# Gate fold of an attention projection held in PSUM banks, and the last context stores in the following block

## The diff under test

The fold goes through score banks of PSUM that no longer hold scores in the last pair. The gate row of a batch element is copied to bank 2; products of weights and gate are written to banks 0 and 1 in turn, and the high and low parts are taken from there. The gated bias is built in bank 0. The second batch element's gate is copied to bank 2 for its part of the bias and for the in-place product of the raw weights. TensorE's early projection matmuls, which reuse those banks, wait for the end of the fold. The last pair's context is no longer stored at the end of attention; the next block issues these four stores first, then the first load of shared weights, and then waits for the stores.

```diff
-        wg = h2[:, 0:2].rearrange("p a r n -> p (a r) n")
...
-                    eng.wait_ge(s_fold, 3 * KT + KT)
+                    eng.wait_ge(s_fold, 3 * KT + 2)
...
             first_ct(PAIRS - 1)
-            eng.wait_ge(s_cn, PAIRS + 1)
-            store_ctx(PAIRS - 1)
...
-            eng.wait_ge(s_fold, 3 * KT)
+            eng.wait_ge(s_fold, 3 * KT + 2 + KT)
+            eng.wait_ge(s_bias, 8)
...
+                folded, gate = ps_s[0:2], ps_s[2]
                 eng.wait_ge(s_wp, 16)
                 eng.wait_ge(s_ga, 16 * B)
-                for k in range(KT):
-                    eng.tensor_tensor(wg[:, k], wp_raw[:, k], ga[:, 0], ALU.mult).then_inc(s_fold, 1)
-                for k in range(KT):
-                    eng.wait_ge(s_fold, k + 1)
-                    eng.tensor_copy(wp_h[:, k], wg[:, k]).then_inc(s_fold, 1)
-                for k in range(KT):
-                    eng.wait_ge(s_fold, KT + k + 1)
-                    eng.tensor_tensor(wp_l[:, k], wg[:, k], wp_h[:, k].bitcast(F32), ALU.subtract).then_inc(s_fold, 1)
+                eng.tensor_copy(gate[:], ga[:, 0]).then_inc(s_fold, 1)
+                for k0 in range(0, KT, 2):
+                    for k in (k0, k0 + 1):
+                        eng.wait_ge(s_fold, 3 * k0 + 1)
+                        eng.tensor_tensor(folded[k % 2][:], wp_raw[:, k], gate[:], ALU.mult).then_inc(s_fold, 1)
+                    for k in (k0, k0 + 1):
+                        eng.wait_ge(s_fold, 3 * k0 + (k - k0) + 2)
+                        eng.tensor_copy(wp_h[:, k], folded[k % 2][:]).then_inc(s_fold, 1)
+                    for k in (k0, k0 + 1):
+                        eng.wait_ge(s_fold, 3 * k0 + (k - k0) + 4)
+                        eng.tensor_tensor(wp_l[:, k], folded[k % 2][:], wp_h[:, k].bitcast(F32), ALU.subtract)\
+                            .then_inc(s_fold, 1)
                 eng.memset(sel[:].bitcast(F32), 0.0).then_inc(s_bias, 1)
                 eng.wait_ge(s_bp, 16)
-                for b in range(B):
-                    rows = slice(2 * HN * b, 2 * HN * (b + 1))
-                    eng.tensor_tensor(bias_g[rows], bias_in[rows], ga[rows, b], ALU.mult).then_inc(s_bias, 1)
+                eng.wait_ge(s_fold, 3 * KT + 1)
+                bias_g = folded[0]
+                rows = [slice(2 * HN * b, 2 * HN * (b + 1)) for b in range(B)]
+                eng.tensor_tensor(bias_g[rows[0]], bias_in[rows[0]], gate[rows[0]], ALU.mult).then_inc(s_bias, 1)
+                eng.wait_ge(s_bias, 2)
+                eng.tensor_copy(gate[:], ga[:, 1]).then_inc(s_fold, 1)
+                eng.wait_ge(s_fold, 3 * KT + 2)
+                eng.tensor_tensor(bias_g[rows[1]], bias_in[rows[1]], gate[rows[1]], ALU.mult).then_inc(s_bias, 1)
                 for k in range(KT):
-                    eng.tensor_tensor(wp_raw[:, k], wp_raw[:, k], ga[:, 1], ALU.mult).then_inc(s_fold, 1)
+                    eng.tensor_tensor(wp_raw[:, k], wp_raw[:, k], gate[:], ALU.mult).then_inc(s_fold, 1)
...
+            for g in range(2 * (S // HALF)):
+                cols = slice(g // 2 * HALF, (g // 2 + 1) * HALF)
+                eng.dma_start(ctx_t[HN * (PAIRS - 1):HN * PAIRS, g % 2, cols], late["cnorm"][HN * g:HN * (g + 1), :])\
+                    .then_inc(s_ctx, 16)
+            load_shared(0)
             eng.wait_ge(s_ctx, 16 * 2 * (S // HALF) * PAIRS)
-            load_shared(0)
             for r in range(2):
                 load_ct(1, r)
```

More of the change, by code:

```diff
@@ L605, in attention @@
         ct, ct_h, ct_l, x1, h2 = late["ct"], late["ct_h"], late["ct_l"], late["x1"], late["h2"]
-        wg = h2[:, 0:2].rearrange("p a r n -> p (a r) n")
         ga = h2[:, 2]
-        bias_in, bias_g = (late["h2t"][:, n].rearrange("p k n -> p (k n)") for n in range(2))
+        bias_in = late["h2t"][:, 0].rearrange("p k n -> p (k n)")
+        late["cnorm"] = cnorm
         bp, sel = late["bp"], late["sel"]
@@ L1019, in fold @@
                 eng.wait_ge(s_bias, 3)
-                eng.tensor_copy(bias_in.bitcast(F32R), bias_g).then_inc(s_bias, 1)
+                eng.tensor_copy(bias_in.bitcast(F32R), bias_g[:]).then_inc(s_bias, 1)
                 for b in range(B):
```

## What the kernel has to compute

```python
mod = (_silu(c) @ wmod).reshape(2, 6, 1, 512)
sa, ca, ga, sb, cb, gb = (mod[:, n] for n in range(6))
ga = (2 * (ga >= 0) - 1) * jnp.maximum(jnp.abs(ga), 0.25)
h = _layernorm(x) * (1 + ca) + sa                  # x: 2 x 1024 x 512
# 16 heads of 32: attn = softmax(q k / sqrt(32)); ctx = attn v
x = x + ga * (ctx @ Wproj.T + bproj)
h = _layernorm(x) * (1 + cb) + sb
x = x + gb * moe_and_shared_ffn(h)                 # 32 experts, top 4
```

## Where the time went without the edit

| | before |
|---|---|
| median of 3 runs, us | 1328.24 (1326.18 to 1328.42) |
| profiled execution, us; its span | 1326.75; 1325.0 |
| TensorE busy, share of span | 93% |
| VectorE busy, share of span | 58% |
| GpSimd addition `acc<-probs`, mean over the kernel | 2409 ns |
| end of the last matmuls of the sums | 669.2 us |
| first matmul of the next block, and idle time before it | 688.31 us, 12.3 us |
| granted TensorE clock, 556 to 632 / 676 to 690 / 690 to 697 us | 1.00 / 0.66 / 0.50 |

### Profiler output for the unedited kernel

The page is one execution under the profiler, slowest core; times in us unless marked ns, Lnnn a source line. Parts: engine busy times, 40 slices in busy tenths (PEclk is TensorE's granted clock), DMA queues, the critical chain, the costliest instruction groups (busy, mean ns, idle before and its releaser), DMA issues. The chain is left out here.

```text
span 1325.0 us, 17369 instructions
## 1 busy us (share of the span) xinstructions
PE 1232.1 (93%) x6120; PEld 763.5 (58%) x6120; DVE 772.0 (58%) x1376; ACT 546.0 (41%) x925; POOL 532.7 (40%) x341
## 2 busy tenths in 40 slices
PE   4988999999999999999848999979999999995986
PEld 2774555555555555554227888866666565664774
DVE  6527666666666666667856877762222422324897
ACT  2520555555555555556614545432222222221432
POOL 2131466666666666557710353550000000025771
PEclk7995999999999999999977999999999999998998
DMA  7613223333332332223034583539878798827550
GB/s 259 225 47 82 57 66 73 74 73 73 73 73 66 74 73 65 65 66 119 18 103 136 197 265 115 175 128 387 321 298 322 274 378 331 330 111 260 173 172 32
DMA packets 79470, 206.40 MB, mean 156 GB/s; under 512 B 22902, under 2 KB 31734, under 8 KB 74520
## 3 DMA queue, kind: packets, MB, share of 16 engines
q1 hardware_dynamic: 68760, 195.80, 44.8%
q0 software_dynamic: 10624, 9.50, 2.5%
HBM read 163.71 MB, written 41.16 MB: 155 GB/s over the span
## 5 line engine op out<-in xcount | busy, mean ns | idle before, releaser
L767 POOL TENSOR_TENSOR acc<-probs 128x1024 f32<-128x1024 f32 x126 | 301.0, 2409 | 188.5 <-PE ps_o L861 185.4
L976 DVE TENSOR_REDUCE mx<-ps_s 128x1 f32<-128x512 f32 x512 | 317.3, 684 | 88.9 <-PE ps_s L813 87.5
L951 ACT ACTIVATE probs<-ps_t 128x512 f32<-128x512 f32 x512 | 271.1, 599 | 145.9 <-PE ps_t L831 126.2
L813 PE MATMUL ps_s<-stack 96*128 96x512 f32 x512 | 220.3, 453 | 5.6 <-issue 4.0
L831 PE MATMUL ps_t<-stack 98*128 98x512 f32 x512 | 206.5, 414 | 3.1 <-ACT probs L951 3.1
L813 PEld LDWEIGHTS ps_s<-stack 96*128 96x128 f32 x512 | 98.0, 196 | 102.6 <-DVE mx L976 62.4
L831 PEld LDWEIGHTS ps_t<-stack 98*128 98x128 f32 x512 | 96.3, 190 | 69.8 <-ACT probs L951 41.3
L842 PE MATMUL ps_o<-probs,v_all 128*32 128x512 f32 x1024 | 136.4, 605 | 0.0
L1443 POOL MEMSET e_gu<- 128x4096 f32 x1 | 3.5, 3522 | 274.2 <-PE ps_b L1566 274.2
L1726 ACT ACTIVATE gu_h<-gu 128x512 fp32r<-128x512 f32 x44 | 27.8, 632 | 171.9 <-DVE gu L1996 171.9
L1430 POOL DMA_INDIRECT xe_d<-h,slot_i x64 | 73.4, 1147 | 58.9 <-DVE slot_i L1860 41.8
(11 more groups left out here) (240 smaller groups left out, 2053.5 us busy)
## 6 DMA issues: line engine op xcount, KB each, us to landing
e_gu<-in_wgu SPq DMA_DIRECT2D x16, 2816.0 KB, 10.3
ws_raw<-in_wsh SPq DMA_DIRECT2D x44, 768.0 KB
stack<-part SPq DMA_DIRECT2D x184, 128.0 KB, 2.3
e_da<-in_wd_a SPq DMA_DIRECT2D x16, 1024.0 KB, 6.0
e_db<-in_wd_b SPq DMA_DIRECT2D x16, 384.0 KB, 7.5
x_sb<-in_x SPq DMA_DIRECT2D x16, 256.0 KB, 4.2
wm<-in_wmod SPq DMA_DIRECT2D x4, 1024.0 KB, 7.2
xe_d<-zero SPq DMA_DIRECT2D x16, 256.0 KB, 9.0
```

The source lines that it names most:

```text
L767: eng.tensor_tensor(acc[:, hd, :], old, new, ALU.add).then_inc(s_add[hd], 1)
L813: eng.matmul(bank(what), stack[0:STACK, u % SLOTS3, hd, qt * P:(qt + 1) * P], stack[0:STACK, u % SLOTS3, 2 + hd, cc * HALF:(cc + 1) * HALF ...
L951: eng.activation(probs[:, (QT * u + kt) % RING, hd, cc * HALF:(cc + 1) * HALF], ps_t[tile % BANKS][:], ACT.Exp, scale=SCALE).then_inc(s_ex, 1)
L976: eng.tensor_reduce(mx[:, u % 2, at, cc:cc + 1], bank(("S", u, m)), AX.X, ALU.max)\
```

## Timing with the edit

New time over old: 0.9889, so faster.

| | before | after |
|---|---|---|
| median, us | 1327.7 (1326.2 to 1328.4) | 1312.9 (1310.8 to 1314.5) |
| ratio, 95% interval | | 0.9889 [0.9872, 0.9906] |
| profiled execution, us; its span | 1326.75; 1325.0 | 1313.53; 1311.8 |
| VectorE busy, us | 772.0 | 758.3 |
| TensorE busy, us | 1232.1 | 1232.2 |

The kernel became 14.8 us faster (12 to 17 by the interval); the two profiled spans differ by 13.2 us. TensorE does the same work; what it lost is idle time around the end of attention: 9.3 us ahead of the next block's first matmul, and 2.5 us ahead of the early projection matmuls, which before waited from 669.2 to 671.7.

What follows compares the result with a forecast made beforehand. VectorE's fold bounds the last pair, then GpSimd's additions: 11 us from earlier normalising plus 1.5 us for block boundary and clock, 12.5 us off 1328.2, predicting 1315.7 us, range 1311.5 to 1320.5.

Steps and rivals of the forecast that it cites:

- The fold's length: VectorE's gate fold, last pair: 20 large operations at 0.69 us, about 4 us small ones, ending near 654 instead of 670.
- One reading behind this: VectorE: an operation of nearly the same shape that reads PSUM averages 692 ns amid the same GpSimd additions.
- The next limit: End of attention: GpSimd normalises only after its last addition, near 664 instead of 675, which gives 11 us.
- The size of the relief for GpSimd: GpSimd beside the fold: three pairs of additions shorten by perhaps 0.5 us each with less VectorE traffic.
- The block boundary: Next block's start: no wait for 1.72 us of store issues; with a better TensorE clock, 1.5 us together.
- The cap: Block boundary: the landing of the context tile, at 693.25 before, limits stores and clock together to 1.5 us.
- The step of the sum that failed: the clock: TensorE at the block boundary: shorter idle, clock better than 0.66; part of 1.5 us shared with the stores.
- The strongest way to slower: Fold gains nothing on the path, later stores delay the context tile by 1.7 us: 1330 us; slower given 0.03.

## Review

### Why the prediction was right

The main cause of the 14.8 us: the fold of the gate into the projection's weights took VectorE 33.7 us before (636.2 to 669.9) and takes 17.2 us now (636.7 to 653.9), and the reciprocal for the pair before last stands behind it in VectorE's program. That pair's normalisation, its stores, and the reciprocal of the last pair all follow. Padding the new fold by 16.1 us of copies inside PSUM put that reciprocal back to 669.8 and took the gain away down to the 2.5 us that the moved stores give. The other way round, moving just this reciprocal into the middle of the old fold gave 6.8 us with the fold's multiplications as slow as before. Of the 13.2 us between the two profiled spans, 11.7 are won up to the last normalisation (which ends at 673.21 instead of 684.93), 2.0 at the block boundary, and 0.5 are given back by the end.

**The fold's length.** The prediction took 20 large operations at the 692 ns of one that reads PSUM, and an end near 654. It ended at 653.9. The multiplication fell from 2436 to 692 ns, because one input and the output are now in PSUM, and GpSimd, which adds two SBUF operands at the same time, no longer meets it. The in-place product of the raw weights, with only an input in PSUM, fell from 1772 to 681 ns, while in the kernel before a subtraction of two SBUF operands took 684 ns when GpSimd was idle. The Trainium skill, "SBUF — State Buffer", section "Who interferes with whom", states that a VectorE instruction with two SBUF inputs contends with a GpSimd instruction that reads SBUF, and that one with at most one SBUF input outside the two-port modes does not. The trace agrees on both: 2436 against 692 ns on VectorE, and 2712 against 2397 ns for GpSimd's additions in the same stretch. The Trainium skill, "VectorE: DVE Perf Modes", section "The TRN2 errata", gives 691 ns for a float32 `tensor_tensor` of 512 columns. The trace agrees with 692.

One reading behind this was wrong and did no harm by luck. The prediction held that the operation that reads PSUM takes 692 ns amid GpSimd's additions. In the kernel before, none of its 32 executions overlaps an addition; here is one of them, between two pairs of additions:

```profile
504.15 4.73 POOL L767 TENSOR_TENSOR acc<-probs 128x1024 f32<-128x1024 f32 x2 [5.79 <-PE ps_o L861]
511.94 0.69 DVE L967 TENSOR_TENSOR part<-ps_s,part 128x512 fp32r<-128x512 f32 x1 [2.67 <-ACT part L924]
513.30 4.73 POOL L767 TENSOR_TENSOR acc<-probs 128x1024 f32<-128x1024 f32 x2 [3.18 <-PE ps_o L861]
```

So this row gave the price without company only. That the price holds in company is shown by the new fold: its four in-place products run from 647.14 to 649.62, inside this pair of additions, at 681 ns each:

```profile
646.10 4.73 POOL L765 TENSOR_TENSOR acc<-probs 128x1024 f32<-128x1024 f32 x2 [1.52 <-PE ps_o L859]
```

**The next limit.** The reciprocal moved 16.0 us, but the prediction let only 11 of them through: GpSimd normalises after its last addition, and this was to be near 664. It was at 663.3, and the step gave 11.7 us. The size of the relief for GpSimd was put at 0.5 us for each of three pairs of additions; they shortened by 0.2, 0.55 and 0.9 us. A fourth pair, ahead of these, runs beside the fold too and was not counted; it shortened by 0.9 us (5.60 to 4.73). The last addition ended 2.0 us earlier in all, where the prediction had about 1.5.

**The block boundary.** The prediction gave 1.5 us for the moved stores and a better clock of TensorE together, and said that the landing of the next context tile would cap them. The measured part is 2.1 us up to that tile's projection beside the short fold (a lead of 13.8 us there, of which 11.7 were won before the boundary), and 1.8 us with the stores moved alone, where the time fell by 2.4 us. Before, 2.3 us passed between the last normalisation (684.93) and GpSimd's first instruction of the next block (687.21); now 0.3 us (673.21 to 673.51). The cap was just reached. The tile is split from 680.79 to 681.42, and VectorE is free for it at 681.41. The tile lands 7.6 us after the last normalisation instead of 8.3, although its stores start later; that the weight load ahead of it starts earlier fits this, but was not tried by itself.

**The step of the sum that failed: the clock.** The prediction counted on a better clock of TensorE after a shorter idle time. The idle time did shrink, from 12.3 to 3.0 us, and the granted clock in it rose from 0.69 to 0.95. But it had fallen again when work came, by the tables of stretches (stretch, its length; then busy us and count for TensorE, weight loads, VectorE, ScalarE, GpSimd; clock; DMA share, GB/s). The idle time and the eight matmuls behind it, in the kernel before:

```profile
675.90:688.30 12.40, 0.14 (x1) 0.00 (x0) 4.70 (x5) 0.42 (x1) 1.46 (x8) 0.69 0.22 61
688.30:691.90 3.60, 3.59 (x8) 2.48 (x8) 1.39 (x2) 0.00 (x0) 0.24 (x2) 0.50 0.74 241
```

and after:

```profile
671.50:674.60 3.10, 0.11 (x1) 0.00 (x1) 2.11 (x3) 0.42 (x1) 1.09 (x7) 0.95 0.12 30
674.60:678.00 3.40, 3.40 (x8) 2.49 (x8) 1.25 (x2) 0.00 (x0) 0.23 (x2) 0.54 0.67 181
```

At 0.54 the eight matmuls behind the boundary ran almost wholly at the lower level, 1.2 GHz, in 3.4 us, against 3.6 us at 0.50 before. The boundary's gain is the stores' alone, within 0.2 us.

**What stays open.** At the second tile's projection the changed kernel leads the one in which only the fold was changed by 2.2 us, at the end of the spans by 0.5 us, and the medians differ by 0.5 us, with intervals that overlap. The profiled executions show where the lead went: it is 1.3 us through the experts of the feed-forward part, 2.0 us again at the start of the kernel's last twelve matmuls (1298.62 against 1300.67), and shrinks to 0.5 us within those. These stretches hold the twelve matmuls, first in the changed kernel, then in the one with only the fold changed (columns as above):

```profile
1298.60:1303.20 4.60, 4.57 (x12) 3.31 (x12) 1.93 (x3) 0.00 (x0) 0.00 (x0) 0.63 0.00 0
1300.60:1303.70 3.10, 2.98 (x12) 2.17 (x12) 1.98 (x4) 0.00 (x0) 0.00 (x0) 1.00 0.00 0
```

At a granted clock of 0.63 they take 4.57 us, at 1.00 only 2.98; in the kernel before (0.63) and with the stores moved alone (0.64) they also took 4.57. So the fold alone leads the kernel before by 11.2 us at the start of these matmuls (1300.67 against 1311.82) and by 12.7 us at the end of the spans: about 1.5 us of its gain come from this faster end, and not from the fold. One execution of each kernel was profiled: how often the end runs at either level, and what decides it, stays open, and with it how much of the medians' difference is the stores'.

**The strongest way to slower** (a fold that gains nothing on the path, and stores that delay the context tile by 1.7 us) did not occur. With the stores moved alone that tile was projected 1.8 us earlier.

### What to carry to other kernels

When VectorE and GpSimd work at the same time on operands in SBUF, look at the mean of the same operation with and without company; where idle PSUM banks are at hand, moving one input there may pay (here 1772 to 681 ns, and 2436 to 692 with the output moved too). Then ask what stands behind the slow block in the engine's own program: a reciprocal of 0.25 us set the end of this stage, and moving it alone, without making anything faster, gave nearly half of the gain. What a block boundary makes all engines wait for, here four store issues, can be issued on its far side if nobody needs it sooner.

### What the runs showed of the hardware

- A cast of 128x384 from SBUF to SBUF took 322 ns with GpSimd idle and 1696 ns among its additions, though it has a single input, so one SBUF input is not always safe from the company; it costs nothing here, as its result is needed only after 667 us.
- A cast of 128x512 from PSUM to SBUF took 0.68 us, where SBUF to SBUF it took 0.41 us when GpSimd was idle (the cast of the gated bias). Moving data to PSUM is a gain against the company, not in itself.
- The same 16 router matmuls a little behind the boundary took 2.99 us in the kernel before at a granted clock of 0.61, 2.63 after (0.71), 3.29 with the fold alone (0.55), and 1.94 with the stores alone and with the padded fold (1.00). So among kernels that differ only in the work ahead, each profiled once, this stage differed by up to 1.35 us. With the stores alone the lead grew from 1.8 us at the boundary to 2.3 us at the first of these matmuls and 3.0 us at the first gate matmul (711.12 against 714.07).
